# Gated cross-attention with a routed feed-forward layer on one core: the value products on four column tiles in lumps of chunks, one normalisation a batch, another order of preparation, and routing weights sent through DRAM

## The chip, the cores and the metric

The kernel runs on one core of one Trainium2 chip. Time is device time in microseconds (us). TensorE (PE in the rows, PEld its weight loads) multiplies into eight PSUM banks; VectorE (DVE), ScalarE (ACT) and GpSimd (POOL) do the rest; SyncE (SP) and ScalarE issue the transfers. The engines run their own instruction lists in order and meet at semaphores.

## The reference, cut to what matters

```python
# x: (4, 512, 128) float32, ctx: (4, 77, 128), mask: (4, 77) True where a key is padding
q = layernorm(x) @ W_Q + b_Q;  k = ctx @ W_K + b_K;  v = ctx @ W_V + b_V   # 16 heads of 8
sim = where(mask, finfo.min, einsum('bhqd,bhkd->bhqk', q, k) / sqrt(8))
x = x + tanh(g_xattn) * (softmax(sim) @ v @ W_O + b_O)
xf = layernorm(x).reshape(2048, 128)
top_v, top_i = top_k(xf @ Wr + expert_bias, 2)          # 8 experts, 2 a token
rw = scatter(softmax(top_v), top_i)                     # (2048, 8)
out = sum_e rw[:, e] * ((silu(xf @ Wg[e]) * (xf @ Wu[e])) @ Wd[e])      # expert width 64
out = out + (silu(xf @ Sg) * (xf @ Su)) @ Sd            # shared expert, width 128
return x + tanh(g_ffn) * out
```

## The kernel before, in words

**Three stretches.** A preparation (masks, the first batch's queries, keys and maxima), then a loop over `now` = 0 to 39 for the attention of the four batches (10 chunks a batch), then steps 40 to 59 for the feed-forward layer (5 chunks a batch: two experts each in four of them, the shared expert in the fifth). The loop is written out four times, once on each compute engine; a table `STEP` (line 93) says at which step each engine does a stage of batch 0, 1, 2 and 3. What stands in the table therefore sets the order on each engine, and semaphores hold an engine that comes too early.

**Attention.** The scores lie with keys on the partitions: 16 heads x 77 keys = 1232 rows, in two halves of 8 heads, each in five chunks of up to 128 rows. `scores(n)` (line 1077) multiplies one chunk for all 512 queries into one of two banks `sring`; `exp(n)` on ACT (line 592) writes the probabilities to one of four buffers `PROB` (`PR`); `weigh(n)` (line 1089), two steps later (`LAG`), multiplies them with `VBD`, a block-diagonal matrix of 128 columns: 64 columns give the numerators (values) of a half's 8 heads, 64 the denominators. Five chunks of a half accumulate in one bank `acc`. This product is in full float32, which the trace shows as two MATMUL records each; the score and feed-forward products are in the float32r format, one record each. `inverse0/1` on ACT takes a Ln and an Exp of the 64 rows of denominators of a half, `normalise0/1` on DVE multiplies; the last half is divided on DVE with a reciprocal in two pieces (`last_normalise`).

**Between the chunks.** For the next batch, PE multiplies queries and keys once more with queries on the partitions (`maximum`, line 1058, 12 units a batch) and DVE takes each unit's row maxima (line 759). `split_max`, a transpose and `max_rows` bring them into the query operand `QX`; the first `scores` of a batch waits for them. Also between the chunks lie `keys_k`, `keys_vr` (the values into `VBD`), `ln1_*`, `t1`, `q`, `project`, `residual`, `ln2`, `t2`, `logits` and the choice of experts (`first_pick`, `pick` on DVE, `routing_weights` on POOL). All of them share the three banks `dring` (freed by DVE's read) or the bank `post`.

**Feed-forward.** `gate_up(n)` (line 1144) makes three float32r products each for gate and up; for an expert chunk a further product (line 1159) spreads the routing weights `RWT` of two experts over 128 partitions into the bank `rw_bank`. ACT takes silu, DVE multiplies silu by the routing weights (`AR`, line 924) and by up (line 926), `down(n)` (line 1161) multiplies with `WDG`. The routing weights come from `routing_rows`: a transpose on PE and a masked copy on DVE (line 781).

**Preparation.** DVE builds masks out of the identity (`MK`, `MI`, `TILE`, `SELE0`, `SEL`, `SELE`, lines 864 to 870) while the first transfers run, then normalises batch 0, mixes the keys' mask, and takes the 12 maxima of batch 0. `keys_k(1)` and `context(1)` (context of batches 2 and 3) stand among these maxima. Products with the identity into unused banks (`spin`, line 1000) keep PE busy there.

Of the kernel before, what the change touches and what calls it, by code (L numbers as in the profile page):

```python
# [34 lines left out]
F32 = mybir.dt.float32  # L35
# [33 lines left out]
PR = 4  # L69
# [4 lines left out]
MAX_RUN = [0, 3, 2, 3, 2, 0, 2]  # L74
MAXJ = [(0, 6), (6, 12), (12, 16)]
# [6 lines left out]
def kx_parts(half, c):  # L82
# [11 lines left out]
    "ln1_stats": [None, None, 0, 7],  # L94
    "ln1_apply": [None, None, 1, 9],
    "t1": [None, None, 3, 10],
    "xnt": [None, None, 2, 11],
    "q": [None, None, 4, 13],
    "qh": [None, None, 3, 11],
    "ql": [None, None, 5, 13],  # L100
    "k": [None, None, 4, 13],
    "kx": [None, None, 3, 14],
    "vr": [1, 5, 8, 17],
    "den": [None, None, None, 12],
    "mx": [None, 0, 9, 20],
    "split_max": [None, 6, 16, 27],
    "mt": [None, 7, 18, 28],
    "inverse0": [9, 17, 26, 36],
    "normalise0": [11, 17, 31, 39],
    "inverse1": [11, 21, 31, None],  # L110
    "normalise1": [13, 23, 33, None],
    "last_normalise": [41, 44],
    "project": [14, 24, 34, 47],
    "residual": [14, 25, 33, 47],
    "ln2": [16, 26, 38, 48],
    "t2": [18, 28, 39, 49],
    "x2h": [17, 27, 39, 49],
    "x2l": [17, 27, 39, 49],
    "logits": [19, 29, 42, 50],
    "sum": [19, 30, 42, 49],  # L120
    "first_pick": [19, 30, 43, 50],
    "pick": [19, 32, 45, 50],
    "rt": [28, 36, 48, 54],
    "ind": [None, 2, 9],
    "wo": [1],
    "bo": [2],
# [11 lines left out]
K1_AT = 7  # L138
# [7 lines left out]
def max_due(step):  # L146

    return [(b, n) for b in range(B) if STEP["mx"][b] is not None and 0 <= step - STEP["mx"][b] < len(MAX_RUN)
            for n in range(sum(MAX_RUN[:step - STEP["mx"][b]]), sum(MAX_RUN[:step - STEP["mx"][b] + 1]))]

# [5 lines left out]
def drain_order():  # L156

    order = [("k", 0)] + [("mx", 0, n) for n in range(K1_AT + 1)] + [("k", 1)]
    order += [("mx", 0, n) for n in range(K1_AT + 1, 3 * NT)] + [("mt", 0)]
# [34 lines left out]

def build(nc, x, ctx, mask, mask_t, g_att, g_ffn, w_q, b_q, b_qx, w_k, b_k, w_v, b_v, w_o, b_o,
          w_r, w_g, w_u, w_d, s_g, s_u, s_d, e_bias, out):
    with ExitStack() as stack:
# [73 lines left out]
        RHL = sb("RHL", [P, B, NT, RR], F32R)  # L271
        RWT = sb("RWT", [P, B, S], F32R)

        AR = sb("AR", [P, 2, S])
        SL, HID, OUT = XNT, PROB, XN

# [4 lines left out]
        rw_bank, y_bank = acc[0], [dring[2], acc[1]]  # L281
        pre = [acc[1], sring[0], post, post]
# [6 lines left out]
        d_out = [sem(f"d_out{b}") for b in range(B)]  # L289
        pool_step = sem("pool_step"); mix_ready = sem("mix_ready"); ls_ready = sem("ls_ready")  # L290
# [22 lines left out]
        s_done = sem("s_done"); pv_done = sem("pv_done");  # L313
# [5 lines left out]
        PREP_MK, PREP_MI, PREP_TILE, PREP_SELE0, PREP_SEL, PREP_SELE, PREP_RV, PREP_AI, PREP_WO, PREP_BVB = range(1, 11)  # L319
# [17 lines left out]
        def _(sp):  # L337

            sp.dma_start(X[:, 0], tok(x, 0)).then_inc(d_x[0], 16)
            for term in range(TERMS):  # L340
                sp.dma_start(BK[GR * term:GR * term + GR, :], b_k).then_inc(d_bk, 16)
            sp.dma_start(X[:, 1], tok(x, 1)).then_inc(d_x[1], 16)
            sp.dma_start(WV[:], w_v).then_inc(d_wv, 16)
            sp.dma_start(BQ[:], col(b_q)).then_inc(d_bq1, 16)
# [31 lines left out]
            for now in range(CHUNKS):  # L376
                for b in due("q", now):
                    send_q(b)
            for b in range(B - 1):
                sp.wait_ge(out_ready, b + 1)  # L380
                sp.dma_start(tok(out, b), OUT[:, b % 2]).then_inc(d_out[b], 16)
# [919 lines left out]
```

## Time and profile before

| | us |
|---|---|
| median of three runs | 163.21 |
| the three runs | 161.85, 163.21, 528.02 |
| the profiled execution | 164.06 |
| its span, first to last instruction | 162.3 |

The rows quoted further down are of the profiled execution. A time of an instruction is its span on the engine; consecutive products overlap by their fill, so the pace of a stream is read from start to start, or from the chain of waits, which cuts the overlap away. "x2" is the number of records merged into a row; what stands in brackets is how long the engine sat idle before and who released it.

### The profile page before, as it was taken

The page shows a single profiled execution, that of the slowest core. Times are in us where ns is not written, and L with a number is a line of the kernel's source. Part 1 is how long each engine was busy: PE and PEld are TensorE (multiplying, and loading weights), DVE is VectorE, ACT ScalarE, POOL GpSimd, SP SyncE. Part 2 cuts the span into 40 slices and gives each one's busy share as a digit, 9 for nine tenths or more (in the row PEclk, how much of TensorE's full clock was granted, in tenths as well). Part 3 has the DMA queues.
Part 4 walks back from the last instruction along what each step waited for, and adds up shares of the span by engine and source line. Part 5 has one row for each costly group of instructions (what it writes and reads, how often), then busy time and mean ns, then how long its engine had stood idle before and what let it go on. Part 6 is the DMA issues. An engine that isn't in the chain of part 4 may idle for free.

```text
span 162.3 us, 2526 instructions
## 1 busy us (share of the span) xinstructions
PE 152.7 (94%) x814; PEld 116.2 (72%) x814; DVE 123.3 (76%) x325; ACT 79.0 (49%) x136; POOL 49.2 (30%) x94
## 2 busy tenths in 40 slices
PE   6989898499999999999999999999999999999993
PEld 6957887488665666665765465669888789888892
DVE  6956969869678888788887837649799978875751
ACT  3349964322698756894639675922121221212210
POOL 7068303036503592303820076100006500800000
PEclk9999999758999999999999999999999999999999
DMA  4892004200034002410000000000000100010011
GB/s 98 252 214 68 4 16 109 69 0 0 8 79 111 3 2 65 102 32 2 0 0 0 0 4 0 0 0 0 4 2 0 67 0 0 4 65 0 0 65 65
DMA packets 8443, 6.11 MB, mean 38 GB/s; under 512 B 4283, under 2 KB 6383, under 8 KB 8431
## 3 DMA queue, kind: packets, MB, share of 16 engines
q1 hardware_dynamic: 7504, 5.65, 13.5%
q10 hardware_dynamic: 927, 0.31, 0.8%
q8 instruction: 6, 0.10, 0.2%
q14 instruction: 6, 0.05, 0.1%
HBM read 2.55 MB, written 1.05 MB: 22 GB/s over the span
## 4 chain that ended last, share of the span: by engine, by line
PE 78%; DVE 11%; issue 4%; ACT 3%; DMA 2%; DVEq 0%; ACTq 0%
PE acc L1102 19%; PE dring L1141 8%; PE sring L1141 8%; PE sring L1085 8%; PE dring L1067 6%; PE dring L1184 6%; PE dring L1055 3%; PE acc L1184 3%; DMA X<-in_x 2%; PE acc L1159 2%; PE post L1113 2%; ACT QX L640 2%; DVE MX L759 2%; PE dring L1045 2%; ACT PROB L597 1%
## 5 line engine op out<-in xcount | busy, mean ns | idle before, releaser
L1102 PE MATMUL acc<-PROB,VBD 128*128 128x512 f32 (+1 forms) x80 | 41.2, 596 | 0.0
L1085 PE MATMUL sring<-QX,KX 128*128 128x512 f32 (+1 forms) x48 | 32.1, 702 | 1.6 <-DVE QX L774 0.9
L597 ACT ACTIVATE PROB<-sring 128x512 f32<-128x512 f32 (+1 forms) x40 | 23.4, 595 | 16.0 <-PE sring L1085 15.6
L759 DVE TENSOR_REDUCE MX<-dring 128x6 f32<-128x462 f32 (+1 forms) x48 | 25.6, 579 | 6.4 <-PE dring L1067 6.3
L650 ACT ACTIVATE XNT<-sring 128x512 f32<-128x512 f32 x20 | 12.0, 598 | 37.5 <-PE sring L1141 37.5
L1085 PEld LDWEIGHTS sring<-QX,KX 128*128 128x128 f32 (+1 forms) x48 | 9.2, 196 | 14.2 <-issue 11.1
L458 POOL TENSOR_TENSOR EX<-EULER,DM 128x4 f32<-128x4 f32 x4 | 4.1, 1015 | 46.9 <-DVE DM L852 46.9
L1067 PE MATMUL dring<-KX,QX 96*128 96x308 f32 (+1 forms) x80 | 17.0, 324 | 0.4 <-issue 0.4
L1067 PEld LDWEIGHTS dring<-KX,QX 96*128 96x128 f32 x80 | 13.7, 206 | 5.0 <-issue 2.7
L924 DVE TENSOR_TENSOR AR<-XNT,acc 128x512 f32<-128x512 f32 x16 | 11.0, 686 | 7.6 <-PE acc L1159 6.4
L1102 PEld LDWEIGHTS acc<-PROB,VBD 128*128 128x128 f32 (+1 forms) x80 | 13.3, 191 | 2.3 <-issue 1.2
L926 DVE TENSOR_TENSOR PROB<-AR,dring 128x512 f32<-128x512 f32 x16 | 11.0, 686 | 0.6
L1184 PEld LDWEIGHTS dring<-WDG,PROB 128*128 128x128 f32 x80 | 10.3, 191 | 0.7
L1184 PE MATMUL dring<-WDG,PROB 128*128 128x128 f32 x80 | 10.6, 276 | 0.0
L1141 PE MATMUL sring<-X2H,WGUH 128*128 128x512 f32 x20 | 10.5, 525 | 0.0
L589 ACT ACTIVATE KX<-KS,MK 96x308 fp32r<-96x308 f32 x16 | 8.1, 544 | 3.7 <-DVE KS L743 3.7
L1184 PE MATMUL acc<-WDG,PROB 128*128 128x128 f32 x60 | 8.4, 276 | 0.0
L1141 PE MATMUL dring<-X2H,WGUH 128*128 128x512 f32 x20 | 8.1, 406 | 0.3 <-DVE PROB L926 0.3
L411 POOL TENSOR_SCALAR VE<-MV 128x4 f32<-128x4 f32 x6 | 1.4, 230 | 22.9 <-DVE MV L698 22.9
L449 POOL TENSOR_TENSOR VBD<-BD,VER 128x640 f32<-128x640 f32 x4 | 5.1, 1268 | 10.1 <-ACT VER L569 6.5
L1184 PEld LDWEIGHTS acc<-WDG,PROB 128*128 128x128 f32 x60 | 7.8, 192 | 0.3
L1000 PE MATMUL sring<-ID 128*128 128x128 f32 x56 | 8.0, 277 | 0.0
(175 smaller groups left out, 317.0 us busy)
## 6 DMA issues: line engine op xcount, KB each, us to landing
QX<-QH SPq DMA_DIRECT2D x24, 64.0 KB, 2.0
X<-in_x SPq DMA_DIRECT2D x4, 256.0 KB, 3.9
QX<-QL SPq DMA_DIRECT2D x12, 64.0 KB, 2.0
out<-XN SPq DMA_DIRECT2D x3, 256.0 KB, 2.0
WGU<-in_L_ffn_Wg SPq DMA_DIRECT2D x1, 256.0 KB, 4.9
WGU<-in_L_ffn_Wu SPq DMA_DIRECT2D x1, 256.0 KB, 5.1
WD<-in_L_ffn_Wd SPq DMA_DIRECT2D x1, 256.0 KB, 2.8
out<-XN SPq DMA_DIRECT2D x2, 128.0 KB, 1.8
```

The lines of the kernel that those rows point to most:

```text
L589: act.activation(KX[0:KR, b % QB].rearrange("p (g c) -> p g c", g=G)[:, :, LK * h:LK * h + LK], KS[:, b % 2].bitcast(F32), ACT.Copy, scale ...
L597: act.activation(PROB[0:rows, n % PR], sring[n % 2][0:rows, :], ACT.Exp, scale=DH ** -0.5).then_inc(exp_ready, 1)
L650: act.activation(SL[:, n % 2], sring[n % 2][:], ACT.Silu).then_inc(silu_ready, 1)
L759: v.tensor_reduce(MX[:, b, t, h0:h1], bank[:, 0:(h1 - h0) * LK].rearrange("p (h k) -> p h k", k=LK), AX.X, ALU.max).then_inc(drained, 1)
L924: v.tensor_tensor(AR[:, n % 2], SL[:, n % 2], rw_bank[:], ALU.mult).then_inc(ar_ready, 1)
L926: v.tensor_tensor(HID[:, n % HR], AR[:, n % 2], bank[:], ALU.mult).then_inc(drained, 1)
L1000: pe.matmul(bank[:, 0:P], ID[:], ID[:], start=True, stop=True)
L1067: last = pe.matmul(bank[:, LK * (h - h0):LK * (end - h0)], QX[0:KR, b % QB, g, P * t:P * t + P], KX[0:KR, b % QB, at:at + LK * (end - h)], ...
L1085: last = pe.matmul(sring[n % 2][0:rows, :], KX[:, b % QB, at:at + rows], QX[:, b % QB, g], start=(k == 0), stop=(k == len(parts) - 1))
L1102: last = pe.matmul(acc[(2 * b + half) % 2][:], VBD[0:rows, b % QB, c, half], PROB[0:rows, n % PR], start=(c == 0), stop=(c == NC - 1))
L1141: last = pe.matmul(bank[:], wt[:, w, at], xt[:, b], start=(k == 0), stop=(k == 2))
L1184: last = pe.matmul(bank[:, D * t:D * t + D], HID[:, n % HR, P * t:P * t + P], WDG[:, c], start=(k == 0 and t in first), stop=(k == FC - 1 ...
```

## The change

- **Values.** `weigh` no longer multiplies one chunk at a time with 128 columns. It takes lumps: the chunks of a batch are computed in a new order (`CHUNK`) so that the first four, the next four and the last two form three lumps. A lump is multiplied twice, first for the denominators (into `den_bank`), one step later for the numerators (`num_bank`); each time four products of 32 columns, each on another 32-column tile of the array (`tile_position=(0, 32 k)`) and into another 32 partitions of the bank. Per batch that is 6 groups of four products in place of 10 products. The last three groups of batch 3 stand together ahead of step 40.
- **Normalisation.** One Ln, one Exp and one product over 128 partitions a batch in place of two over 64; batch 3 is treated like the others, and `last_normalise` with its reciprocals goes.
- **Routing weights.** For batches 0 and 1 the transposed weights are copied to `RWS`, sent by SP to DRAM and read back, each row spread over 64 partitions, into the parts of `QX` that batches 1 and 2 no longer need. DVE multiplies with these; the spreading product on PE stays for batches 2 and 3 alone.
- **Preparation and order.** `WK` is sent by SP, the masks' mixing comes ahead of the first normalisation on DVE, the heads of a maximum are split 4, 6, 6, `keys_k(1)` moves from the maxima of batch 0 to step 0, `context(1)` to behind them, `TILE`, `SELE0` and `SELE` to behind `max_rows(0)`; `kx(1)` moves to step 1; `STEP` is rewritten. `PROB` has seven buffers.

```diff
-PR = 4
+PR = 7
-MAX_RUN = [0, 3, 2, 3, 2, 0, 2]
-MAXJ = [(0, 6), (6, 12), (12, 16)]
+MAX_RUN = [[], [2, 2, 3, 3, 2], [0, 5, 2, 2, 1, 1, 1], [1, 3, 3, 2, 0, 1, 2]]
+IN_DRAM = 2
+MAXJ = [(0, 4), (4, 10), (10, 16)]
+CHUNK = [(0, 0), (0, 3), (1, 0), (1, 3), (0, 1), (0, 4), (1, 1), (1, 4), (0, 2), (1, 2)]
+LUMP_END = [4, 8, 10]
+UNITS = [[(0, 0), (1, 1), (2, 2), (3, 3)], [(4, 0), (5, 1), (6, 2), (7, 3)], [(8, 0), (8, 1), (9, 2), (9, 3)]]
...
-    "k": [None, None, 4, 13],
+    "k": [None, 0, 1, 13],
-    "mx": [None, 0, 9, 20],
+    "mx": [None, 2, 10, 20],
...
+    "inverse": [11, 21, 32, 39],
+    "normalise": [13, 23, 35, 39],
...
-    "rt": [28, 36, 48, 54],
+    "rt": [24, 40, 47, 54],
...
+def lumps_due(step):
+    return [(b, part, num) for b in range(B) for part in range(LUMPS) for num in range(2)
+            if step == min(CH * b + LUMP_END[part] - 1 + LAG + num, CHUNKS)]
...
+            def send_weights(b):
+                sp.wait_ge(drained, DRAIN[("rt", b)] + 1)
+                for t in range(NT):
+                    sp.dma_start(rw_dram[b, :, P * t:P * t + P], RWS[RR * t:RR * t + E, b % 2]).then_inc(d_rws[b], 16)
+                sp.wait_ge(d_rws[b], 16 * NT)
+                sp.wait_ge(s_done, CH * (b + 2))
+                for half in range(2):
+                    sp.dma_start(RWX[b][FE * half:FE * half + FE],
+                                 rw_dram[b].rearrange("(o c j) s -> j o c s", j=2, o=1)[half].to_broadcast([FE, EC, S])).then_inc(d_rwx[b], 16)
...
             def exp(n):
-                if n >= PR:
-                    act.wait_ge(pv_done, n - PR + 1)
+                if n >= PR and (n - PR) % CH in [0] + LUMP_END[:-1]:
+                    for k in range(4):
+                        act.wait_ge(pv_done[k], 2 * (LUMPS * ((n - PR) // CH) + ([0] + LUMP_END[:-1]).index((n - PR) % CH) + 1))
...
+            def inverse(b):
+                for k in range(4):
+                    act.wait_ge(pv_done[k], 2 * LUMPS * (b + 1) - 1)
+                act.activation(LD[:], den_bank[:], ACT.Ln).then_inc(ln_ready, 1)
...
+            def normalise(b):
+                v.wait_ge(rd_ready, b + 1)
...
+                v.tensor_tensor(AT[:], num_bank[:], RD[:], ALU.mult).then_inc(at_ready, 1)
...
+                    elif b >= POOL_AR:
+                        v.wait_ge(d_rwx[b], 32)
+                        v.tensor_tensor(AR[:, n % 2], SL[:, n % 2], RWX[b][:, c], ALU.mult).then_inc(ar_ready, 1)
...
-            def weigh(n):
...
-                pe.wait_ge(exp_ready, n + 1)
-                last = pe.matmul(acc[(2 * b + half) % 2][:], VBD[0:rows, b % QB, c, half], PROB[0:rows, n % PR],
-                                 start=(c == 0), stop=(c == NC - 1))
+            def weigh(b, part, num):
...
+                pe.wait_ge(exp_ready, CH * b + LUMP_END[part])
+                for bank in ((den_bank, num_bank)[num],):
+                    for i, k in UNITS[part]:
+                        half, c = CHUNK[i]
+                        at, rows = GR * (k if num else k ^ 2), chunk_rows(c)
+                        pe.matmul(bank[GR * k:GR * k + GR, :], VBD[0:rows, b % QB, c, half, at:at + GR], PROB[0:rows, (CH * b + i) % PR],
+                                  start=(part == 0), stop=(part == LUMPS - 1), tile_position=(0, GR * k)).then_inc(pv_done[k], 1)
...
+                if now == CHUNKS:
+                    for b, part, num in lumps_due(now):
+                        weigh(b, part, num)
```

The first place is TensorE from step 37 on, up to the first gate product (L1102 or L1143 the value products, L1085 or L1127 the scores, `acc0` and `acc1` their two banks, L1141 or L1181 the gate product, L1119 `t2`). Before:

```order
L1102 MATMUL acc0<-PROB,VBD 128x512
L1085 MATMUL sring1<-QX,KX 128x512 x2
L1102 MATMUL acc1<-PROB,VBD 128x512
L1085 MATMUL sring0<-QX,KX 128x512
L1102 MATMUL acc1<-PROB,VBD 128x512
L1085 MATMUL sring1<-QX,KX 104x512
L1119 MATMUL post<-ID,XN2 128x128 x4
L1102 MATMUL acc1<-PROB,VBD 128x512
L1141 MATMUL sring0<-X2H,WGUH 128x512
```

In the change, from step 35 on:

```order
L1143 MATMUL acc0<-PROB,VBD 32x512 x4
L1127 MATMUL sring0<-QX,KX 128x512
L1143 MATMUL acc1<-PROB,VBD 32x512 x4
L1127 MATMUL sring1<-QX,KX 104x512
L1127 MATMUL sring0<-QX,KX 128x512 x2
L1127 MATMUL sring1<-QX,KX 128x512 x2
L1143 MATMUL acc0<-PROB,VBD 32x512 x4
L1143 MATMUL acc1<-PROB,VBD 32x512 x4
L1143 MATMUL acc0<-PROB,VBD 32x512 x4
L1143 MATMUL acc1<-PROB,VBD 32x512 x4
L1181 MATMUL sring0<-X2H,WGUH 128x512
```

A product a step has become a group of four of 32 columns in some steps, and four groups stand ahead of the first gate product (L1181).

The second place is VectorE from `max_rows(0)` (L774 or L825) into the loop's first steps; L759 are maxima of batch 1. Before:

```order
L774 CAST QX<-dring2 32x4x128 x2
L695 BN_STATS ST1<-X 128x6 x4
L698 BN_AGGR MV1<-ST1 128x2 x4
L759 TENSOR_REDUCE MX<-dring0 128x6
L759 TENSOR_REDUCE MX<-dring1 128x6
```

In the change:

```order
L825 CAST QX<-dring1 32x4x128 x2
L940 TENSOR_REDUCE TILE<-ID 128x4
L941 TENSOR_REDUCE SELE0<-ID 128x8
L943 CAST SELE<-SELE0 128x512
L987 TENSOR_SCALAR WOG<-WO,TG 128x128
L988 COPY BVB<-BV 128x128
L786 TENSOR_TENSOR KF<-dring2,BK 96x308
L791 CAST KS<-KF 96x308
L793 TENSOR_TENSOR KS<-KF,KS 32x308
L801 TENSOR_TENSOR VBD<-dring0,BD 128x4x2x64
```

Three mask builders and the keys of batch 1 (L786 to L793) now stand between `max_rows(0)` and the first maxima of batch 1, which stood two steps earlier before.

## Rows read from the trace of the kernel before

**Rows 1.** The page: busy time by engine, and the chain that ended last.
```profile
PE 152.7 (94%) x814; PEld 116.2 (72%) x814; DVE 123.3 (76%) x325; ACT 79.0 (49%) x136; POOL 49.2 (30%) x94
...
PE 78%; DVE 11%; issue 4%; ACT 3%; DMA 2%; DVEq 0%; ACTq 0%
```

**Rows 2.** Busy time by stretch, cut at the first scores of each batch.
```profile
31.43:52.15 20.72, 20.71 (x96) 15.24 (x96) 16.11 (x49) 11.55 (x20) 7.55 (x8) 0.86 0.15 36
52.15:73.70 21.55, 20.74 (x100) 13.28 (x98) 17.98 (x49) 16.17 (x28) 8.91 (x8) 1.00 0.17 41
73.70:91.19 17.49, 16.99 (x74) 10.79 (x75) 14.85 (x45) 10.67 (x18) 6.17 (x12) 1.00 0.00 0
91.19:103.74 12.55, 12.55 (x45) 7.18 (x46) 8.26 (x27) 8.36 (x15) 6.19 (x12) 1.00 0.00 1
103.74:159.20 55.46, 55.18 (x331) 46.93 (x330) 40.98 (x89) 14.19 (x23) 8.63 (x20) 1.00 0.04 15
```
The columns are from:to and its length, then busy time with instructions of PE, PEld, DVE, ACT, POOL, then granted clock, DMA share, GB/s.

**Rows 3.** The same view, cut where DVE ends each max_rows.
```profile
31.36:49.29 17.93, 17.85 (x80) 13.23 (x81) 13.98 (x38) 9.10 (x16) 6.27 (x6) 0.83 0.10 23
49.29:72.02 22.73, 22.27 (x111) 14.79 (x109) 18.78 (x51) 17.26 (x30) 10.19 (x10) 1.00 0.22 53
72.02:89.45 17.43, 16.97 (x76) 10.79 (x76) 14.68 (x45) 10.60 (x19) 6.17 (x12) 1.00 0.00 0
89.45:103.74 14.29, 13.89 (x51) 7.72 (x51) 9.84 (x32) 9.80 (x18) 6.19 (x12) 1.00 0.00 1
```

**Rows 4.** The chain in order of time: start, us, what; one value product, one spreading product.
```profile
98.24 0.86 PE acc L1102 x2
...
154.35 0.23 PE acc L1159
```

**Rows 5.** Groups by line: shapes, count, busy us, mean ns, idle before.
```profile
L1102 PE MATMUL acc<-PROB,VBD 128*128 128x512 f32 x64 | 33.0, 596 | 0.0
...
L790 DVE TENSOR_TENSOR AT<-acc,RD 64x512 f32<-64x512 f32 x7 | 4.8, 685 | 2.5 <-ACT RD L608 2.4
...
L608 ACT ACTIVATE RD<-LD 64x512 f32<-64x512 f32 x7 | 4.4, 628 | 0.2
...
L798 DVE RECIPROCAL RD<-acc 64x256 f32<-64x256 f32 x2 | 3.5, 1752 | 0.1
...
L870 DVE CAST SELE<-SELE 128x512 fp32r<-128x512 f32 x1 | 1.5, 1509 | 0.0
...
L866 DVE TENSOR_REDUCE TILE<-ID 128x4 f32<-128x128 f32 x1 | 0.3, 287 | 0.0
...
L867 DVE TENSOR_REDUCE SELE<-ID 128x8 f32<-128x64 f32 x1 | 0.3, 253 | 0.0
```

**Rows 6.** Timeline of the preparation: start, us, engine, instruction, idle before.
```profile
15.87 0.64 DVE L759 TENSOR_REDUCE MX<-dring 128x6 f32<-128x462 f32 x1 [1.24 <-PE dring L1067]
...
23.93 0.64 DVE L759 TENSOR_REDUCE MX<-dring 128x6 f32<-128x462 f32 x1 [1.19 <-PE dring L1067]
...
29.91 1.20 ACT L640 ACTIVATE QX<-dring 32x512 fp32r<-32x512 f32 x2 [1.51 <-PE dring L1075]
...
31.43 1.19 PE L1085 MATMUL sring<-QX,KX 128*128 128x512 f32 x2 [0.89 <-DVE QX L774]
```

**Rows 7.** Timeline of DVE: the keys of batch 2, the statistics of batch 3.
```profile
43.23 0.47 DVE L736 TENSOR_TENSOR KF<-dring,BK 96x308 f32<-96x308 f32 x1 [0.75 <-PE dring L1045]
...
44.09 0.47 DVE L743 TENSOR_TENSOR KS<-KF,KS 32x308 fp32r<-32x308 f32 x1
...
49.32 0.87 DVE L695 BATCH_NORM_STATS2 ST<-X 128x6 f32<-128x128 f32 x4
50.23 0.38 DVE L698 BATCH_NORM_AGGREGATE MV<-ST 128x2 f32<-128x6 f32 x4
```

**Rows 8.** Timeline of ACT at the first silu.
```profile
104.10 1.28 ACT L650 ACT_TABLE_LOAD   x1
```

**Rows 9.** Transfers: out<-in, queue, count, KB each, us from issue to landing.
```profile
WGU<-in_L_ffn_Wg SPq DMA_DIRECT2D x1, 256.0 KB, 4.9
...
out<-XN SPq DMA_DIRECT2D x2, 128.0 KB, 1.8
```

More of the change, by code:

```diff
@@ L135, in due @@
     return [b for b, at in enumerate(STEP[stage]) if at == step]
-K1_AT = 7
 def max_unit(b, n):
@@ L146, in max_due @@
 def max_due(step):
-    return [(b, n) for b in range(B) if STEP["mx"][b] is not None and 0 <= step - STEP["mx"][b] < len(MAX_RUN)
-            for n in range(sum(MAX_RUN[:step - STEP["mx"][b]]), sum(MAX_RUN[:step - STEP["mx"][b] + 1]))]
+    return [(b, n) for b in range(B) if STEP["mx"][b] is not None and 0 <= step - STEP["mx"][b] < len(MAX_RUN[b])
+            for n in range(sum(MAX_RUN[b][:step - STEP["mx"][b]]), sum(MAX_RUN[b][:step - STEP["mx"][b] + 1]))]
 def repeats_due(step):
@@ L156, in drain_order @@
 def drain_order():
-    order = [("k", 0)] + [("mx", 0, n) for n in range(K1_AT + 1)] + [("k", 1)]
-    order += [("mx", 0, n) for n in range(K1_AT + 1, 3 * NT)] + [("mt", 0)]
+    order = [("k", 0)] + [("mx", 0, n) for n in range(3 * NT)] + [("mt", 0)]
     for step in range(CHUNKS + FFN):
@@ L497, in _ @@
                         ffn_weights(part)
+                if CHUNKS <= now and ffn_chunk(now - CHUNKS)[0] < POOL_AR and ffn_chunk(now - CHUNKS)[1] < EC:
+                    weighted(now - CHUNKS)
                 for b in due("project", now):
@@ L656, in _ @@
                     silu(now - CHUNKS)
-                for half in range(2):
-                    for b in due(f"inverse{half}", now):
-                        inverse(b, half)
+                for b in due("inverse", now):
+                    inverse(b)
                 for b in due("mt", now):
@@ L670, in _ @@
                     indicator(s)
+                if now == STEP["kx"][1]:
+                    kx(1)
                 for b in range(2, B):
@@ L930, in _ @@
                     hidden(now - CHUNKS)
-                for half in range(2):
-                    for b in due(f"normalise{half}", now):
-                        normalise(b, half)
-                for part in due("last_normalise", now):
-                    last_normalise(part)
+                for b in due("normalise", now):
+                    normalise(b)
                 for b, n in max_due(now):
@@ L1182, in down @@
                         bank = post
-                    last = pe.matmul(bank[:, D * t:D * t + D], HID[:, n % HR, P * t:P * t + P], WDG[:, c],
+                    last = pe.matmul(bank[:, D * t:D * t + D], HID[:, hid_slot(n), P * t:P * t + P], WDG[:, c],
                                      start=(k == 0 and t in first), stop=(k == FC - 1 and t in final), skip_group_check=True)
@@ L1268, in _ @@
                     routing_rows(b)
-                if LAG <= now < CHUNKS + LAG:
-                    weigh(now - LAG)
+                if now < CHUNKS:
+                    for b, part, num in lumps_due(now):
+                        weigh(b, part, num)
                 elif now >= CHUNKS + LAG:
```

288 lines of the change are left out of this document (145 added, 143 removed).

## The prediction, as it was put on record before the changed kernel had run

> **What bounds the kernel now.** First the busy shares: TensorE is busy 94% of the span, VectorE 76%, ScalarE 49%, and the chain that ended last runs over TensorE for 78% [rows 1]. So time taken off TensorE counts, until VectorE is met. Where it counts is read from the busy time by stretch, cut at the first scores of each batch [rows 2]: in the four attention stretches TensorE is idle 0.01, 0.81, 0.50 and 0.00 us, in the feed-forward stretch 0.28 us of 55.46. The same view cut where VectorE ends each max_rows [rows 3] shows how near VectorE is: 13.98, 18.78, 14.68 and 9.84 us busy, 57.3 of 72.4 us. The price of one value product on the path is read from the chain in order of time: 0.86 us for its two records [rows 4]. Its instruction row says 596 ns for one record [rows 5], so in a stream each record takes 0.43 us and the first 0.17 us of it is fill that the product before hides. Forty of them are 34.4 us.
>
> The profiled execution took 164.06 us for a span of 162.3, so 1.76 us lie around the span; it stands 0.85 us above the median of 163.21. The sum below is made against it. About 2% (under 159.9 or over 166.5 us) is what a measurement of this kernel tells from no change.
>
> **Price of a group of four.** The trace has no product on a 32-column tile. Least: the four run at once in a full stream, 0.86 us [rows 4]. Most: one after another, 4 x 0.86 = 3.44 us. I take 1.02 us (0.596 + 0.43, [rows 5]): all four at once, but with the fill of the first record laid bare, because a group has no product of its kind ahead of it. It is nearest to the rows since the instruction is the same apart from its columns. Weight loads become 192 in place of 80, on a lane busy 72% [rows 1]; at 1.02 they are hidden under the products. So 24 groups cost 24.5 us in place of 34.4.
>
> By the Trainium skill, page "TensorE: Matmul & The Clock Gate", Part 3, four packed tiles with 512 columns ran 3.07 times as fast as one after another. That would make a group 1.12 us (an estimate from that page) and the sum some 2 us longer; no row here shows it.
>
> **Preparation (to the first scores, 31.43 us [rows 6]).** The keys of batch 1 leave VectorE's row of maxima: 1.33 us, from the first to the end of the last of the three operations of batch 2's [rows 7]. The wait of 1.19 us at 23.93, in which TensorE was at context(1), goes with it [rows 6]. One residual operation of the queries enters: 0.69, priced as another 512-column operation [rows 5]. Context(1) now ends behind the maxima, and its three copies on ScalarE stand ahead of max_rows(0), which before began at 29.91 and took 1.20 [rows 6]; copies of that size cost up to 0.63 each [rows 5], part of it under the last maxima: 0.9 us. Together 31.43 - 1.33 - 1.19 + 0.69 + 0.9 = **30.5** (29.6 if the copies hide, 31.5 if the wait returns elsewhere). The three mask builders that leave the start free nothing, since VectorE then waited for x.
>
> **First batch's chunks (20.72 us before).** TensorE: 20.71 - 8 x 0.86 [rows 2, 4] + 3 groups x 1.02 + under 1 for the keys of batch 1 = 17.6 us. VectorE must get from max_rows(0) to max_rows(1) before the scores of batch 1: 13.98 busy before [rows 3], now with 1.51 + 0.29 + 0.25 for the mask builders [rows 5], 1.33 for the keys of batch 1 and 1.28 for the statistics of batch 3 (0.87 and 0.38 with their gap, [rows 7], two steps earlier than before): 18.6, and 1.0 for the start, where it waits for TensorE. VectorE becomes the bound: **19.6**. The granted clock of this stretch was 0.86 [rows 2], so TensorE ran part of it at 1.2 GHz, and may do so longer where it waits more; with 2 us to spare against VectorE that is hidden.
>
> **Second batch's chunks (21.55).** TensorE 20.74 - 10 x 0.86 + 6 x 1.02 = 18.3, and 0.3 of waits: **18.6**. VectorE 18.78 - 1.28 - 2 x 0.69 (three half normalisations of 685 ns become one whole one, [rows 5]) = 16.1, below it.
>
> **Third and fourth (17.49 + 12.55).** TensorE 16.99 + 12.55 - 20 x 0.86 + 12 x 1.02 = 24.6; VectorE 24.5 before, less one X2L, two masked copies and two half normalisations, about 21.4. With 1.0 for hand-overs **25.6**. Stages that only change their step here (t2, logits, choice of experts) stay on the same two engines and cancel.
>
> **Feed-forward (55.46, to 159.20).** Two value products leave, three groups come ahead of the first gate: -1.72 + 3.06. Eight spreading products go: 8 x 0.23 [rows 4] = -1.84. At step 40 a wait opens: the last denominators end 2.0 us into the step, Ln and Exp (0.63 each with a start, [rows 5]) to 3.6, then the table load of 1.28 [rows 8], which before ran under products, then silu of gate 0 to 5.5 and its multiplication to 6.2; behind that multiplication stands the second up product, because the transposed weights of batch 1 take the other bank: TensorE waits some 1.0 us. VectorE waits for normalise(3) there; what is queued behind it is hidden(0), which waits for the same silu. The two reciprocals of 1.75 us [rows 5] free VectorE where TensorE is the bound: nothing.
>
> The weights of batch 1 are ready for SP some 7.5 us into step 40 (behind hidden(0) and X2L on VectorE); four small writes and their landing take 3.7, then two transfers of 512 KB. 128 KB took 1.8 us, 256 KB on a busy queue 4.9 [rows 9], so the two land 3.5 to 10 us later: at 15 to 21. VectorE needs them for step 46 at about 18.8. It may wait 0 to 2.2 us: 0.5. Behind it on SP stand only outputs that are not ready. Batch 0's weights go out at step 24 and have 16 steps. Together **56.5**.
>
> The waits that exp gains cost nothing: the group it waits for stands ahead of its own scores in TensorE's list.
>
> **Sum.** 30.5 + 19.6 + 18.6 + 25.6 + 56.5 + 3.1 (the end, 159.20 to 162.3) = 153.9, with 1.76 around it 155.7, against 164.06; 0.85 lower on the median's scale: **155 us**, 5% faster.
>
> **Rivals.**
> - *The two records of a product hold the tiles back.* Each float32 product is two records on its tile, [rows 4] and the count of 80 for 40 products. If records start strictly in order, the second record of tile 0 waits 0.43 us for the first, and tile 1 cannot start before it: only neighbours overlap, a group takes 5 x 0.43 = 2.15 us. Then TensorE binds everywhere: 30.5 + 21.4 + 25.3 + 38.6 + 59.9 + 3.1 = 178.8, on the same scale **180 us**, slower. It decides from a group of 1.4 us on: 8.4 us of gain over the 21 groups where TensorE binds is 0.4 each above 1.02. For it: no row here shows a record that overtakes another. Against it: no record here ever had a free tile to go to. Chance 0.13. The same page of the Trainium skill, Part 3, states this order: products are strict first-in first-out, in start and end. Its traces had one record a tile, so no run here or there shows what a second one does.
> - *The tiles do not run at once at all* (the change does not do what it says): 3.44 us a group, 30.5 + 25.3 + 33.1 + 54.1 + 63.8 + 3.1 = 209.9, about **211 us**. Chance 0.03.
> - *The gain is eaten.* Changing between whole-width and 32-column products costs a second fill, 0.17 us, at 21 groups: 3.5 us. And with VectorE busy about 56 of 64 us in the attention, hand-overs like the 1.24 and 1.19 us of [rows 6] come once more a batch, or the weights of batch 1 land late: 2 to 5 us. **161 us** (158.5 to 165). For it: in the first batch VectorE is already the bound. Against: VectorE has 2 us or more to spare in the others. Chance 0.22. The Trainium skill, "TensorEngine Tiling (Array Packing)", Tiling Modes, states that changing the tiling mode drains TensorE; no row here shows a change of mode.
> - *Better:* groups at 0.86 and none of the waits that I added (2.8 us): 3.4 + 2.8 us less, **149 us**. Chance 0.04.
>
> **How the numbers follow.** Forecast 0.58 (150 to 158.5). Range 148 to 165: it takes in the price bounds of the unknown terms, the better case and the eaten gain, 0.84 in all, a little of which lies at its edges; the two cases with tiles held back are left out. Faster by over 2%: 0.58 + 0.04 + 0.08 of the eaten gain = 0.70; within 2% the rest of that case, 0.14; slower 0.16.
>
> **What would show it.** In the timeline of TensorE a group of four: eight records that start within a few tens of ns by tile and end after about 1 us (right), or step by 0.43 us (first rival). First scores at 30 to 31 us; the scores of batch 1 about 20 us later with VectorE near full and TensorE waiting for keys or maxima; step 40 near 94 to 95 us; one wait of about 1 us in the first two feed-forward steps; VectorE's wait for the transferred weights under 1 us at step 46. The forecast is wrong above all if the group costs more than 1.4 us, next if VectorE's busy time cannot be packed as tightly as assumed.

## The result and the profile after

The changed kernel takes 161.3 us in the median of its runs (160.56 to 161.47), 0.988 of the time before (95% interval 0.984 to 0.992): 1.2% faster, where 5% was forecast, and less than the 2% by which the prediction tells a change from none. In the first trial of whole-width values below, three of six executions lay over 1.5% above the fastest; its time there is the median of the other three. The page has TensorE (PE) at a smaller share than in [rows 1] and VectorE (DVE) with twice its share of the chain:

```profile
PE 144.5 (91%) x912; PEld 103.2 (65%) x912; DVE 114.4 (72%) x318; ACT 73.6 (46%) x130; POOL 48.6 (31%) x90
...
PE 62%; DVE 23%; ACT 7%; issue 3%; DMA 2%; POOL 1%; DVEq 0%; ACTq 0%
```

Busy time by stretch answers to [rows 2] (same columns). The cuts are the first scores of each batch and, as in the prediction's terms, the beginning of step 40, one group after 99.52 (0.99 us, some 0.1 more than a group takes; that tenth belongs to the last stretch):

```profile
29.29:49.92 20.63, 18.38 (x110) 12.72 (x110) 18.67 (x57) 13.27 (x24) 7.70 (x8) 0.92 0.19 46
49.92:70.97 21.05, 19.31 (x127) 11.13 (x128) 15.44 (x41) 13.15 (x23) 8.87 (x8) 1.00 0.18 45
70.97:87.28 16.31, 14.29 (x90) 6.77 (x91) 13.78 (x40) 8.62 (x15) 6.96 (x11) 1.00 0.12 36
87.28:100.51 13.23, 12.56 (x84) 5.43 (x88) 6.92 (x29) 7.36 (x13) 2.78 (x5) 1.00 0.18 38
100.51:155.69 55.18, 54.60 (x350) 45.79 (x343) 37.71 (x87) 15.34 (x25) 10.63 (x25) 1.00 0.13 35
```

Length less PE's busy time is PE's idle time: 2.25, 1.74, 2.02, 0.67 and 0.58 us, 7.3 in all; the same five stretches had 1.6 before [rows 2]. Against the prediction's terms the stretches are +1.0, +2.45, +3.9 (third and fourth) and -1.3 us, the preparation -1.2, the end as forecast: 158.8 us of span where 153.9 was summed.

A group of four in PE's timeline (start, us, what; a line joins records of one kind):

```profile
88.12 1.07 PE L1143 MATMUL acc<-PROB,VBD 128*32 128x512 f32 x8
...
88.58 0.61 PE L1143 MATMUL acc<-PROB,VBD 128*32 128x512 f32 x4
89.12 0.50 PE L1127 MATMUL sring<-QX,KX 128*128 128x512 f32 x1
89.55 1.06 PE L1143 MATMUL acc<-PROB,VBD 128*32 128x512 f32 x8
90.55 0.50 PE L1127 MATMUL sring<-QX,KX 128*128 128x512 f32 x1
90.89 0.17 PE L1169 MATMUL post<-WRX,X2H 128*128 128x16 f32 x1
```

The four tiles do run at once: the first records of all four start at 88.12, the second ones at 88.58 (four of them in 0.61 us, where one takes 0.59), and the next product starts 1.00 us after the group did. The first rival is out. But the score products around the group are longer than in a stream: 0.43 us from 89.12 to 89.55, between two groups, and 0.34 from 90.55 to 90.89, behind one; a spreading product of the same 512 columns took 0.23 [rows 4]. The weight loads (PEld) show what differs:

```profile
88.12 0.16 PEld L1143 LDWEIGHTS acc<-PROB,VBD 128*32 128x32 f32 x8 [0.17 <-issue]
89.12 0.19 PEld L1127 LDWEIGHTS sring<-QX,KX 128*128 128x128 f32 x1 [0.84 <-issue]
89.55 0.16 PEld L1143 LDWEIGHTS acc<-PROB,VBD 128*32 128x32 f32 x8 [0.24 <-ACT PROB L649]
90.55 0.19 PEld L1127 LDWEIGHTS sring<-QX,KX 128*128 128x128 f32 x1 [0.84 <-ACT PROB L649]
```

No weights are loaded under the product ahead when TensorE goes from the whole width to a group or back: the lane is idle 0.84 us in each group, and the next load starts with the product that needs it. At step 40 groups follow one another:

```profile
99.52 3.64 PE L1143 MATMUL acc<-PROB,VBD 128*32 128x512 f32 x32
103.09 0.50 PE L1181 MATMUL sring<-X2H,WGUH 128*128 128x512 f32 x1
103.43 0.40 PE L1181 MATMUL sring<-X2L,WGUH 128*128 128x512 f32 x1
```

Four groups in 3.57 us, of which 0.09 is the last one's longer end: 0.87 each, the price of one whole-width product. So a group costs some 0.86 us, and each excursion to the tiles some 0.3 on top: 0.1 at the product before, 0.1 at the group's end, 0.1 at the product after.

What PE waited for between 29 and 103 us, the longest (us in total, times, longest):

```profile
PE sring L1127 <- ACT QX L689: 1.7, 2, 1.3
PE dring L1117 <- DVE MHL L818: 1.3, 3, 0.5
PE dring L1109 <- ACT KX L640: 1.2, 1, 1.2
...
PE post L1153 <- DVE QL L771: 0.7, 1, 0.7
PE post L1153 <- DVE AT L845: 0.6, 2, 0.4
```

These are hand-overs: the maxima's way back into the scores, the keys of batch 1, the normalised values.

### The profile page after: what moved, and what is told of

Same layout as the page of the kernel before. It is cut to its first block, busy times and chain, and to the rows that moved or that the text cites. A ratio compares the mean times of both kernels' runs of the same rounds, so it can differ in the third digit from the quotient of the medians.

```text
span 158.8 us, 2703 instructions
## 1 busy us (share of the span) xinstructions
PE 144.5 (91%) x912; PEld 103.2 (65%) x912; DVE 114.4 (72%) x318; ACT 73.6 (46%) x130; POOL 48.6 (31%) x90
## 4 chain that ended last, share of the span: by engine, by line
PE 62%; DVE 23%; ACT 7%; issue 3%; DMA 2%; POOL 1%; DVEq 0%; ACTq 0%
PE acc L1143 9%; PE dring L1181 9%; DVE MX L810 8%; PE sring L1181 8%; PE sring L1127 6%; PE dring L1223 6%; PE acc L1223 4%; PE dring L1109 3%; PE post L1153 3%; DVE XN L762 3%; PE dring L1097 2%; ACT QX L689 2%; DMA MASKT<-in_mask_BxS_bk 2%; ACT PROB L649 2%; DVE ST L745 2%
## 5 line engine op out<-in xcount | busy, mean ns | idle before, releaser
L1143 PE MATMUL acc<-PROB,VBD 128*32 128x512 f32 x192 | 24.9, 603 | 0.0
L1127 PE MATMUL sring<-QX,KX 128*128 128x512 f32 (+1 forms) x48 | 20.8, 477 | 3.3 <-ACT QX L689 1.7
L1127 PEld LDWEIGHTS sring<-QX,KX 128*128 128x128 f32 (+1 forms) x48 | 8.3, 189 | 21.3 <-issue 10.9
L1109 PEld LDWEIGHTS dring<-KX,QX 96*128 96x128 f32 x80 | 12.8, 190 | 4.5 <-DVE MX L810 1.9
L1181 PE MATMUL sring<-X2H,WGUH 128*128 128x512 f32 x20 | 9.6, 478 | 0.0
L966 DVE TENSOR_TENSOR AR<-XNT,acc 128x512 f32<-128x512 f32 x8 | 5.5, 687 | 5.3 <-PE acc L1198 4.2
L1181 PE MATMUL dring<-X2H,WGUH 128*128 128x512 f32 x20 | 8.2, 411 | 0.6 <-DVE PROB L962 0.6
L1181 PE MATMUL sring<-X2H,WGUL 128*128 128x512 f32 x20 | 7.9, 395 | 0.0
L1181 PE MATMUL dring<-X2L,WGUH 128*128 128x512 f32 x20 | 7.9, 394 | 0.0
```

The lines of the kernel that those rows point to most:

```text
L966: v.tensor_tensor(AR[:, n % 2], SL[:, n % 2], rw_bank[:], ALU.mult).then_inc(ar_ready, 1)
L1109: last = pe.matmul(bank[:, LK * (h - h0):LK * (end - h0)], QX[0:KR, b % QB, g, P * t:P * t + P], KX[0:KR, b % QB, at:at + LK * (end - h)], ...
L1127: last = pe.matmul(sring[n % 2][0:rows, :], KX[:, b % QB, at:at + rows], QX[:, b % QB, g], start=(k == 0), stop=(k == len(parts) - 1))
L1143: pe.matmul(bank[GR * k:GR * k + GR, :], VBD[0:rows, b % QB, c, half, at:at + GR], PROB[0:rows, (CH * b + i) % PR], start=(part == 0), sto ...
L1181: last = pe.matmul(bank[:], wt[:, w, at], xt[:, b], start=(k == 0), stop=(k == 2))
```

## Experiments

Two theories. **1**: the start and end of each excursion, which no load hides, ate the gain. **2**: hand-overs between engines ate it. All times are medians, to be set against 161.3 of the changed kernel; the interval given is that of the ratio to the kernel before. An execution's time tends to go with its mean granted clock: the changed kernel took 161.26 to 161.47 us at 0.979 and 160.56 to 161.33 at 0.989. A gain of under 1 us is therefore also read between executions of the same mean clock.

**Two groups back to back.**
```
-            if step == min(CH * b + LUMP_END[part] - 1 + LAG + num, CHUNKS)]
+            if step == min(CH * b + LUMP_END[part] - 1 + LAG, CHUNKS)]
```


> The denominator group and the numerator group of a lump stand back to back in TensorE's list (one step, no whole-width product between them), so TensorE changes 12 times to the 32-column tiles and back instead of 24 times. Theory 1 (the bare start and end around each group, 0.20 to 0.27 us, ate the gain): 12 of them go, 2.4 to 3.2 us less than the changed kernel, 158.1 to 158.9 us. Theory 2 (hand-overs and the new order on VectorE and ScalarE ate it): within 0.5 us of the changed kernel's 161.3.

Measured 159.69 us (0.976 to 0.985), 1.6 less. PE's timeline of this kernel:

```profile
88.19 1.92 PE L1143 MATMUL acc<-PROB,VBD 128*32 128x512 f32 x16
90.04 0.50 PE L1127 MATMUL sring<-QX,KX 128*128 128x512 f32 x1
90.38 0.17 PE L1169 MATMUL post<-WRX,X2H 128*128 128x16 f32 x1
```

Two groups take 1.85 us and one score 0.34, in place of 1.00 + 0.43 + 1.00 + 0.34 above: that is the excursion saved, less what the score would have taken anyway. As the last groups stood together already, 21 excursions became 11, so 10 x 0.3 = 3 us should leave TensorE. In the profiles its busy time from the first scores to the same place in the last products fell by 1.8 us (119.1 to 117.3), and its idle time rose by 0.6 (7.3 to 7.8). Two of its waits grew (from 1.3 and 0.6 us), and that for ScalarE's copies fell from 1.7 to 0.5:

```profile
PE dring L1117 <- DVE MHL L818: 1.9, 3, 0.8
PE post L1153 <- DVE AT L845: 1.7, 2, 1.2
```

Both theories hold a part; what became of the rest of the 3 us was not separated.

**The mask builders back at the start** (three operations of VectorE moved ahead of its wait for the mask).
```
             max_rows(0)
-            v.tensor_reduce(TILE[:], ...)
-            v.tensor_reduce(SELE0[:], ...)
-            v.tensor_copy(SELE[:], ...)
...
+            v.tensor_reduce(TILE[:], ...)
+            v.tensor_reduce(SELE0[:], ...)
+            v.tensor_copy(SELE[:], ...)
             v.wait_ge(d_mask, 32)
```


> The three mask builders of VectorE (2.05 us in the trace of before) go back to the start of the preparation, where VectorE waits for its first input; nothing else is changed. Theory 2 (VectorE binds the first batch's chunks, 20.63 us long): 1 to 2 us less than 161.3, 159.3 to 160.3. Theory 1 (TensorE's changes of mode bind there): at most 0.5 us less, 160.8 to 161.3.

Measured 160.69 us (0.981 to 0.989), 0.6 less. The 2.05 us was too much; in the changed kernel the three take 0.98 us (29.22 to 30.13). And the 0.6 can't be told from the clock: at a mean clock of 0.989 this kernel took 160.63 to 160.88 us, the changed one 160.56 to 161.33. The profiled execution had 1.00; its first batch's chunks, with 17.87 us of work on VectorE:

```profile
29.42:49.08 19.66, 16.89 (x110) 11.17 (x110) 17.87 (x54) 13.27 (x24) 7.71 (x8) 1.00 0.20 48
```

The kernel of the clock's experiment further down, with the masks in this stretch and 18.68 us of work on VectorE, takes 19.70 us at the same clock. So the builders' place is worth 0.04 us there: without them VectorE waits 0.8 us for the first keys of batch 1 instead.

**All routing weights spread by TensorE again.**
```
-IN_DRAM = 2
+IN_DRAM = 0
```


> The routing weights of all four batches are spread by TensorE again (8 products of 0.23 us come back, no weights go through DRAM); all else as in the changed kernel. If the step through DRAM is worth the products it removes: 1.84 us more than 161.3, 163.1 us. If VectorE's or the transfer's timing in the feed-forward steps ate that gain: within 0.5 us of 161.3. Neither theory on the groups of four speaks of it.

Measured 163.01 us (0.996 to 1.002), 1.7 more. The way through DRAM gives about what its eight products cost (8 x 0.23 = 1.84), and VectorE's list of waits in the changed kernel has none for the transferred weights.

**Values on the whole width, first try** (two inverses and two normalisations a batch, as before).
```
-                        pe.matmul(bank[GR * k:GR * k + GR, :], VBD[..., at:at + GR], PROB[...], ..., tile_position=(0, GR * k))
+                    last = pe.matmul(acc[half][:], VBD[0:rows, b % QB, c, half], PROB[0:rows, (CH * b + i) % PR], ...)
...
+                for half in range(2):
+                    act.activation(LD[num], acc[half][den, :], ACT.Ln).then_inc(ln_ready, 1)
```


> The changed kernel with its preparation, order of steps, lumps and DRAM weights, but with the values as whole-width products again: 40 of 0.86 us instead of 24 groups of four; the inverse and the normalisation of a batch are again done in two halves, which adds two short activations and one short multiplication a batch. Theory 1 (a group costs about 1.25 us with its bare start and end): 34.4 - 30.0 = 4.4 us more than 161.3, 165.7 us, so the rest of the change costs some 2.5 us against before. Theory 2 (a group costs 1.02 us, the rest of the change took the gain): 34.4 - 24.5 = 9.9 us more, 171.2 us.

Measured 174.62 us (1.067 to 1.078), more than either. In the profile, of an execution of 177.88 us, PE's waits for the normalised values rose to 4.5 us and that for the first multiplication of the feed-forward to 1.8, both behind the second inverse on ScalarE; what the shorter executions waited for was not seen. This kernel measures the second inverse as much as the tiles, so it settles nothing.

**Values on the whole width, one inverse a batch** (the same products; beside them only this, and waits that count one product in place of four). This kernel times the order of work and computes no attention: numerators and denominators are mixed up in its banks, and the inverse is that of a constant.
```
-                act.activation(LD[:], den_bank[:], ACT.Ln).then_inc(ln_ready, 1)
+                act.activation(LD[:], den_bank[:], ACT.Ln, scale=0.0, bias=SMALL[:]).then_inc(ln_ready, 1)
```


> The changed kernel with the values as 40 whole-width products in its lumps and order, as before, but this time with its one inverse and one normalisation a batch, so that no further operation is added; numerators and denominators are then mixed up in the two banks, and the inverse is that of a constant. Theory 1 (a group costs 0.86 plus 0.30 of excursion): 34.4 - 24 x 1.16 = 6.6 us more than 161.3, 167.9 us; the rest of the change then costs 4.7 us against before. Theory 2 (a group costs no more than the 1.02 of the prediction): 9.9 us or more, 171.2 us or above; the rest then costs 8 us.

Measured 166.32 us (1.015 to 1.024): the tiles are worth 5.0 us in this order, near the 6.6 of theory 1 and far from 9.9. Everything else in the change together costs 3 us against before. Its second, third and fourth batch:

```profile
51.44:73.48 22.04, 20.54 (x100) 13.64 (x100) 15.43 (x41) 13.36 (x23) 8.85 (x8) 1.00 0.15 37
73.48:90.60 17.12, 16.07 (x64) 9.70 (x63) 13.45 (x40) 8.72 (x15) 6.96 (x11) 1.00 0.18 44
90.60:108.50 17.90, 17.25 (x61) 9.50 (x61) 6.92 (x29) 7.71 (x14) 4.46 (x9) 1.00 0.09 19
```

TensorE is idle 1.50, 1.05 and 0.65 us here, 3.2 in all, against 1.3 before [rows 2] and 4.4 in the changed kernel. So 1.9 of the 3.1 us more are there without the tiles: they came with the rest of the change (order of steps, one normalisation, weights through DRAM).

**Copies of the maxima shared out.**
```
-ROWS = [2, 3, 3, 3]
+ROWS = [2, 2, 2, 2]
...
-                for b in due("mt", now - 1):
-                    max_rows(b, 2)
```


> The changed kernel with the copies of the transposed maxima of batches 1 to 3 shared out evenly: two on ScalarE and two on VectorE instead of three and one, so that none stands behind an exponential. Theory 2 (hand-overs took the gain): the waits of 0.37 and 1.31 us of the scores on ScalarE's copies go, 1.0 to 1.5 us less than 161.3, 159.8 to 160.3 us. Theory 1 (only the excursions): within 0.5 us of 161.3, since the copy moves on to VectorE, which then is late.

Measured 160.58 us (0.980 to 0.988), 0.7 less; the wait for ScalarE's copies is gone from its list of waits, and one of 0.6 us for VectorE's second layer norm, which now stands behind a second copy, is new. At a mean clock of 0.977 to 0.979 the gain is 0.5 (160.61 to 160.91 against 161.26 to 161.47). So theory 2's waits are on the path, for less than they last. With pairs and masks:

> Three edits together: the two groups of a lump back to back, the mask builders at the start, two copies of the maxima on each of ScalarE and VectorE. Alone they were worth 1.6, 0.6 and 0.7 us in the medians. If they work at different places: 2.9 us less than 161.3, 158.4 us. If a saved wait returns as another: about 159.7, that of the pairs alone.

160.12 us (0.979 to 0.990): not below the pairs alone. The wait for the normalised values of the pairs is in it (1.7 us in two times); what took the rest of the other two savings was not separated.

**A probe for the change of mode**: one short product more ahead of each gate product, on a tile and, as control, on the whole width.
```
+                pe.matmul(sring[n % 2][0:GR, 0:P], WGUH[:, 0, 0:GR], X2H[:, b, 0:P], start=True, stop=True, tile_position=(0, 0))
                 split_product(sring[n % 2], 0, c, b, gate_done)
```


> The changed kernel with one more product of 128 columns on one 32-column tile ahead of every gate product of the feed-forward steps (20 of them, its result is overwritten), so TensorE leaves the whole-width mode and comes back 20 times more where it is the bound. Theory 1 (an excursion to the tiles costs about 0.30 us beyond the product itself: 0.10 before, 0.09 in the last pass, 0.11 after): 20 x (0.11 + 0.30) = 8 us more than 161.3, 169.5 us, and 5 to 6 us more than the same probe on the whole width. Theory 2 (a change of mode costs nothing): the same as the whole-width probe within 0.5 us.

> The control for the probe: the same additional product of 128 columns ahead of every gate product, 20 of them, but on the whole width, so no mode is changed. Both theories: 20 x 0.11 = 2.2 us more than 161.3, 163.5 us (0.11 is the step between products of 128 columns in the trace).

162.82 and 162.77 us: no difference. As theory 1 was put, it had fallen, unless the short products around hid the price. So the probe was put between long ones, after the gate's three products, with 512 columns:

> The probe again, at a place where the products around it are long: one more product of 512 columns (single record) on one 32-column tile between the gate and the up products of each of the 20 feed-forward steps, its result overwritten by the up products. The first probe stood between short products of 128 columns, whose weight loads may have hidden the wait for the array to empty. Theory 1 (TensorE empties the array at each change of mode, so the next weights are not loaded under a long product): 20 x (0.23 + 0.30) = 10.6 us more than 161.3, 172 us, 5 to 6 us more than its control. Theory 2 (a change of mode costs nothing, as the first probe says): the same as its control within 0.5 us, some 166 us.

> The control of this probe: the same product of 512 columns between gate and up products, on the whole width. Both theories: 20 x 0.23 = 4.6 us more than 161.3, 165.9 us.

165.40 and 165.42 us: again none. The weights of the tile are loaded under the product ahead (its load at 123.36, its product at 123.58), and so are the next:

```profile
123.36 0.39 PE L1181 MATMUL sring<-X2H,WGUL 128*128 128x512 f32 x1
123.58 0.40 PE L1192 MATMUL dring<-X2H,WGUH 128*32 128x512 f32 x1
123.81 0.40 PE L1181 MATMUL dring<-X2H,WGUH 128*128 128x512 f32 x1
```
```profile
123.36 0.11 PEld L1192 LDWEIGHTS dring<-X2H,WGUH 128*32 128x32 f32 x1
123.58 0.19 PEld L1181 LDWEIGHTS dring<-X2H,WGUH 128*128 128x128 f32 x1
```

For a product of one record on the first tile the change of mode costs nothing. The whole group at that place:

> The probe with a whole group at this place: four products of two records and 512 columns on the four 32-column tiles, as the values are done. Theory 1 (0.86 for the group and 0.30 for the way in and out): 20 x 1.16 = 23.2 us more than 161.3, 184.5 us. Theory 2 (no price on the change): 20 x 0.86 = 17.2 us more, 178.5 us.

183.82 us, 22.5 more, 1.13 a group: the price is there. What a group has and the probe had not: two records a product, tiles that do not begin at column 0, four tiles. One product of two records alone, on the first tile, on the second, and on the whole width:
```
+                pe.matmul(bank[32:64, :], WGUH[:, 0, 32:64].bitcast(F32), X2H[:, b].bitcast(F32), start=True, stop=True, tile_position=(0, 32))
```


> One product of two records and 512 columns on the first 32-column tile alone, between gate and up products, 20 times. The single-record product on this tile cost what its whole-width control cost, the group of four cost 1.13 us. Theory 1a (the way in and out costs with any product of two records on a tile): 20 x (0.86 + 0.27) = 22.6 us more than 161.3, 183.9 us. Theory 1b (it costs only with other tiles than the first, or with several): 20 x 0.86 = 17.2 us more, 178.5 us.

> The same product on the second 32-column tile (columns 32 to 63) alone. Theory 1a: 183.9 us, as on the first tile. Theory 1b, if a tile that does not begin at column 0 makes TensorE empty the array: 183.9 us here and 178.5 us on the first tile; if only several tiles at once do: 178.5 us on both.

> The control that the tiles' two-record probes lacked: one product of two records and 512 columns on the whole width between gate and up products, 20 times. Theory 1a (a product of two records is dear only on a tile): 20 x 0.86 = 17.2 us more than 161.3, 178.5 us. Rival (a product of two records costs 1.11 at this place on any width, since gate and up products have one record): 183.4 us, as on the tiles.

183.24, 183.57 and 177.30 us. So a product of two records costs 0.30 us more on a tile ((183.24 - 177.30) / 20) than on the whole width, on the first tile as on the second; three more tiles beside it add 0.03 at most. The control ran in another session than the tiles' two; set against the kernel before of its own session (163.25 and 163.58), the price is 0.28. Its timeline on the second tile, and the loads:

```profile
121.27 0.40 PE L1181 MATMUL sring<-X2H,WGUL 128*128 128x512 f32 x1
121.60 1.05 PE L1192 MATMUL dring<-X2H,WGUH 128*32 128x512 f32 x2
122.58 0.50 PE L1181 MATMUL dring<-X2H,WGUH 128*128 128x512 f32 x1
122.92 0.40 PE L1181 MATMUL dring<-X2L,WGUH 128*128 128x512 f32 x1
```
```profile
121.60 0.14 PEld L1192 LDWEIGHTS dring<-X2H,WGUH 128*32 128x32 f32 x2 [0.36 <-DVE PROB L971]
122.57 0.19 PEld L1181 LDWEIGHTS dring<-X2H,WGUH 128*128 128x128 f32 x1 [0.84 <-issue]
```

0.33 us, 0.98 and 0.34 from start to start, as around a group in the kernel. Theory 1a is shown for these products: a product of two records on a tile is dear, one of one record is not. The two also differ in type (float32, and float32r for the one of one record), which these kernels cannot tell apart from the records; nor does a run show why the loads stop.

**TensorE kept busy before the first scores.**
```
             context(1)
+            spin(sring[1], 4)
             max_rows(0)
-            spin(sring[1], 3)
+            spin(sring[1], 7)
```


> The changed kernel with TensorE kept busy by eight more idle products of 128 columns in its two waits before the first scores (26.5 to 29.3 us), after which the granted clock was 0.50 for 4 us in its trace. If that stretch at 1.2 GHz lies on the path of the first batch's chunks: about 1 us less, 160.3 us (with the masks moved a profiled execution whose clock stayed at 1.00 had this stage at 19.66 us instead of 20.63). If VectorE sets the end there anyway: 161.3 us within 0.4.

159.90 us (0.975 to 0.983), 1.4 less. The stretches around it, of the changed kernel and of this one (PE's busy time stands behind the length, the granted clock third from the end):

```profile
26.00:28.00 2.00, 1.06 (x10) 1.00 (x10) 1.45 (x5) 1.06 (x4) 0.50 (x1) 1.00 0.48 113
28.00:30.00 2.00, 1.11 (x9) 0.90 (x8) 1.90 (x5) 1.14 (x3) 0.77 (x1) 0.92 0.41 101
30.00:32.00 2.00, 2.00 (x12) 2.00 (x12) 1.41 (x6) 1.61 (x2) 0.00 (x0) 0.50 0.41 100
32.00:34.00 2.00, 2.00 (x16) 1.90 (x16) 1.54 (x6) 0.76 (x2) 0.00 (x0) 0.73 0.00 0
```
```profile
30.00:32.00 2.00, 2.00 (x19) 1.90 (x19) 1.87 (x7) 1.69 (x2) 0.00 (x0) 1.00 0.40 98
32.00:34.00 2.00, 1.47 (x14) 1.15 (x12) 1.94 (x8) 1.95 (x5) 0.00 (x0) 1.00 0.14 33
...
29.78:49.48 19.70, 16.89 (x110) 11.16 (x110) 18.68 (x57) 13.25 (x24) 7.71 (x8) 1.00 0.20 48
```

In the changed kernel TensorE is busy half of 26 to 30 us and then runs at 1.2 GHz for some 3.4 us (worked out from 0.92, 0.50 and 0.73 of three stretches of 2 us); kept busy, it stays at 2.4 GHz, and the first batch's chunks take 19.70 us instead of 20.63. The first scores of the kernel kept busy stand 0.49 us later, so 0.4 us is left between these two profiled executions; the 1.4 is between the medians, and the changed kernel's median execution had a mean clock of 0.979, its profiled one 0.989.

**The edits together.**

> Pairs of groups, mask builders at the start and the eight idle products together. If the clock's stretch and the excursions are separate prices: 159.7 (pairs) less 1.0, 158.7 us. If not: 159.7 us.

159.49 us (0.971 to 0.982), 0.2 under the pairs, where 1.0 was to be had. The wait of 1.2 us for the normalised values of batch 2 stood in it still, and in its profile the clock fell all the same, later: to 0.58 and 0.57 in the two stretches from 36 to 40 us, behind TensorE's wait of 1.3 us for the keys of batch 1. With that projection one step later and four more idle products:
```
-    "project": [14, 23, 34, 46],
+    "project": [14, 23, 35, 46],
...
+                        if b == 1:
+                            pe.wait_ge(exp_ready, now)
+                            spin(sring[(now + 1) % 2], 4)
                         pe.wait_ge(kx_ready, HG * (b + 1))
```


> Pairs of groups, mask builders at the start and eight idle products, and with them four idle products of 128 columns in TensorE's wait for the keys of batch 1 (1.3 us) and the projection of batch 2 one step later (its wait of 1.2 us for the normalised values was new with the pairs). If the granted clock stays at 1.00 and the wait goes: 1.0 to 1.5 us less than the 159.5 of the three edits, 158.0 to 158.5. If other waits follow: 159.5 us.

158.45 us, 0.973 of the time before (0.969 to 0.978) and 2.85 us under the changed kernel: the best version here. But this last step's 1.0 us cannot be told from the clock: the one execution of the three edits with a mean clock of 1.00 took 158.45 us, and three of this kernel with 1.00 took 158.42 to 158.54. TensorE's wait for the normalised values fell from 1.7 to 0.5 us, and no gain from that is shown. Its profiled execution was its slowest run, 159.75 us, with the clock at 0.51 from 68 to 70 us, in the second batch; its other five took 158.09 to 158.54.

## Why the prediction was wrong

What happened is the rival that the gain is eaten, at its 161 us, given 0.22. By the prediction's own steps:

- **Price of a group, 1.02 us: the step that failed first.** It was 0.86 in itself and 1.16 with its excursion (0.30 by the probes). The prediction laid one fill bare, and hid the weight loads "under the products". They are not hidden at either end, and the product behind pays too. 18 excursions up to step 39 lie where TensorE binds (6, 6, 6), at 0.14 beyond the price: 2.5 us.
- **Hand-overs: 0.3 us in the second batch, 1.0 in the third and fourth.** Measured as idle time of TensorE: 1.74 and 2.69, 3.1 us more. With whole-width products and all else as changed the three batches have 3.2 us, so 1.9 of the 3.1 came with the rest of the change, whose new steps the prediction let cancel in the third and fourth batch, and 1.2 came with the tiles: TensorE is busy 64.5 us of the four attention stretches instead of 71.0 [rows 2], and less of the work of VectorE and ScalarE (maxima, transposition, copies, exponentials) lies under it. That such waits are on the path is shown for the copies alone (0.5 to 0.7 us); what each of the others costs is only read from the trace.
- **First batch's chunks, 19.6 us.** The stretch takes 19.70 us when the clock stays up, and VectorE is busy 18.67 us where 18.6 was summed. That the sum came out is luck: of the masks' 0.98 us (2.05 in the sum) some 0.8 lie in the stretch, the other operations took 1.3 more than summed, and with the masks moved away the stretch still takes 19.66. So VectorE's busy time alone does not set this stretch. What failed is "that is hidden" of the clock: at 1.2 GHz for a part of it the chunks took 0.9 us longer in the profile, and the medians differ by 1.4.
- **Preparation, 30.5 us**: 29.29. The copies of context(1), priced at 0.9, lie under the splitting of the maxima, for which TensorE waits anyway, so the lower end, 29.6, was right:

```profile
27.06 0.22 DVE L818 SCALAR_TENSOR_TENSOR MHL<-MX,MHL 128x64 fp32r<-128x64 f32 x1
27.16 0.20 ACT L620 ACTIVATE VER<-post 128x20 f32<-128x20 f32 x1
...
27.43 0.30 PE L1117 MATMUL dring<-ID,MHL 128*128 128x128 f32 x1 [0.94 <-DVE MHL L818]
```

- **Feed-forward, 56.5 us**: 55.18. Three groups that stand together cost 2.6 us, not 3.06; the wait at the second up product was 0.58 us (at 106.58, for the multiplication of the first hidden chunk), not 1.0; nothing waited for the weights from DRAM, priced at 0.5. That the eight products give 1.84 us: measured 1.7.

The two pages of the Trainium skill that the prediction set beside its rows: "TensorEngine Tiling (Array Packing)", Tiling Modes, says that a change of the tiling mode drains TensorE. Here the change had a price for products of two records (0.30 us there and back) and none for a product of one (165.40 against 165.42 us); no trace shows whether the array was emptied. From the Trainium skill's "TensorE: Matmul & The Clock Gate", Part 3, the estimate of a group was 1.12 us; its 3.07 was measured on tiles of 32 rows, these have 32 columns, and a group took 0.87 in a run and 1.16 with its excursion. The strict order that Part 3 of this page of the Trainium skill states did not hold the tiles back here: the second records start 0.46 us after the first ones, on four tiles within 0.02 us.

Sum of the errors: 2.5 + 3.1 + 1.0 - 1.2 - 1.3 = 4.1 of the 4.9 us between 153.9 and 158.8. The other 0.8 is busy time of TensorE in the second to fourth batch (46.2 us, where 18.3 + 24.6 were summed and the excursions add 2.5) and was not separated.

## To carry to other kernels

A price read inside a uniform stream holds there only: when an edit alternates two kinds of work on TensorE, price the passage each way, by the product before and the product after, and put groups of one kind together. When a change holds a new order of steps and shorter products together, time each alone: here the rest of the change cost 3 us, and the tiles gave 5. And look at the granted clock behind the waits of TensorE, and compare executions of the same clock: here 3.4 us at 1.2 GHz followed two waits of 0.9 us, eight idle products in them were worth 1.4 us in the median, and two other gains, of 0.6 and 1.0 us, could not be told from the clock.

## What was not expected of the hardware

- A product of two records on a 32-column tile stops the early loading of weights before and after it (0.30 us together); a product of one record on the same tile does not (0.00 us).
- Four such products on four tiles take 0.87 us in a run of groups, no more than one on the whole width (0.86), and a weight load of 32 columns takes 0.11 us where one of 128 takes 0.19.
